# Attention and feed-forward block: the keys of the first stage stored by four sequences instead of by 128 features

### Which function is being tuned?

```python
def _L0_xattn_ref(query, key_in, value, mask, w_q, b_q, w_k, b_k, w_v, b_v, w_out, b_out):
    q = _split_heads(query @ w_q.T + b_q)
    k = _split_heads(key_in @ w_k.T + b_k)
    v = _split_heads(value @ w_v.T + b_v)
    scores = jnp.einsum('bhqd,bhkd->bhqk', q, k) / jnp.sqrt(jnp.float32(D_K))
    scores = jnp.where(mask == 0, jnp.float32(-1000000000.0), scores)
    attn = jax.nn.softmax(scores, axis=-1)
    out = jnp.einsum('bhqk,bhkd->bhqd', attn, v)
    out = out.transpose(0, 2, 1, 3).reshape(query.shape[0], -1, D_MODEL)
    return out @ w_out.T + b_out

x = x + _L0_xattn_ref(_layernorm(x), ctx_1024, ctx_1024, mask, w_q, b_q, w_k, b_k, w_v, b_v, w_out, b_out)
x = x + _L0_ffn_ref(_layernorm(x), ...)
```

### Which lines change?

Two `k_out` buffers take the place of three, and each holds a whole chunk (four sequences, both parts, four groups of features) in the order of `k_kept_dram`. ScalarE and VectorE write their 308 columns into it as four pieces of 77. One store for a chunk takes the place of eight, with runs of 2 x 4 x 77 numbers (2464 bytes) in place of 77. ScalarE waits for a buffer once in a chunk, from the third chunk on.

```diff
-    NKO = 3
+    NKO = 2
...
-        k_out = [sb(f"k_out{i}", [P, 2, CHUNK], F32R) for i in range(NKO)]
+        k_out = [sb(f"k_out{i}", [P, CHUNK_B, 2, KT, KEYS], F32R) for i in range(NKO)]
...
-            for n in range(NK):
-                c, g = n // KT, n % KT
-                sp.wait_ge(k_lo, n + 1)
-                for part in (HI, LO):
-                    sp.dma_start(
-                        k_dram[c * CHUNK_B:(c + 1) * CHUNK_B, :, part, g, :].rearrange("b p k -> p b k").bitcast(F32),
-                        k_out[n % NKO][:, part, :].rearrange("p (b k) -> p b k", k=KEYS).bitcast(F32),
-                    ).then_inc(k_kept[n % NKO], 16)
+            for c in range(NC):
+                sp.wait_ge(k_lo, c * KT + KT)
+                sp.dma_start(
+                    k_dram[c * CHUNK_B:(c + 1) * CHUNK_B].rearrange("b p t g k -> p b (t g k)").bitcast(F32),
+                    k_out[c % NKO][:, :, :, :, :].rearrange("p b t g k -> p b (t g k)").bitcast(F32),
+                ).then_inc(k_kept[c % NKO], 16)
...
-                if n >= NKO:
-                    act.wait_ge(k_kept[n % NKO], 32 * (n // NKO))
-                nc.scalar.activation(k_out[n % NKO][:, HI, :], bank[n % NB][:, 0:CHUNK], ACT.Identity,
+                if g == 0 and c >= NKO:
+                    act.wait_ge(k_kept[c % NKO], 16 * (c // NKO))
+                nc.scalar.activation(k_out[c % NKO][:, :, HI, g, :],
+                                     bank[n % NB][:, 0:CHUNK].rearrange("p (b k) -> p b k", k=KEYS), ACT.Identity,
                                      bias=bk[:, g:g + 1]).then_inc(k_hi, 1)
...
                 nc.vector.scalar_tensor_tensor(
-                    out=k_out[n % NKO][:, LO, :], in0=bank[n % NB][:, 0:CHUNK], scalar=bk[:, g:g + 1],
-                    in1=k_out[n % NKO][:, HI, :].bitcast(F32), op0=ALU.add, op1=ALU.subtract).then_inc(k_lo, 1)
+                    out=k_out[c % NKO][:, :, LO, g, :],
+                    in0=bank[n % NB][:, 0:CHUNK].rearrange("p (b k) -> p b k", k=KEYS), scalar=bk[:, g:g + 1],
+                    in1=k_out[c % NKO][:, :, HI, g, :].bitcast(F32), op0=ALU.add, op1=ALU.subtract).then_inc(k_lo, 1)
```

More of the change, by code:

```diff
@@ L289, in _ @@
             for i in range(NKO):
-                sp.wait_ge(k_kept[i], 32 * len(range(i, NK, NKO)))
+                sp.wait_ge(k_kept[i], 16 * len(range(i, NC, NKO)))
             for i in range(NVO):
@@ L358, in _ @@
             for n in range(NK):
-                g = n % KT
+                c, g = n // KT, n % KT
                 dve.wait_ge(k_hi, n + 1)
                 nc.vector.scalar_tensor_tensor(
-                    out=k_out[n % NKO][:, LO, :], in0=bank[n % NB][:, 0:CHUNK], scalar=bk[:, g:g + 1],
-                    in1=k_out[n % NKO][:, HI, :].bitcast(F32), op0=ALU.add, op1=ALU.subtract).then_inc(k_lo, 1)
+                    out=k_out[c % NKO][:, :, LO, g, :],
+                    in0=bank[n % NB][:, 0:CHUNK].rearrange("p (b k) -> p b k", k=KEYS), scalar=bk[:, g:g + 1],
+                    in1=k_out[c % NKO][:, :, HI, g, :].bitcast(F32), op0=ALU.add, op1=ALU.subtract).then_inc(k_lo, 1)
                 if n in (4, 8):
```

### What did one profiled run look like?

One profiled execution on the slowest core, in us unless ns is written; L12 is line 12 of the kernel. 1 busy time (PEld: TensorE's weight loads), 2 busy tenths in 40 slices (PEclk: granted clock), 3 DMA queues, 4 the chain that ended last, 5 costly groups with the idle time before them and its releaser, 6 DMA issues.

```text
span 2055.4 us, 34129 instructions
## 1 busy us (share of the span) xinstructions
PE 1897.8 (92%) x9080; PEld 1543.9 (75%) x9080; DVE 1615.5 (79%) x2357; ACT 1424.8 (69%) x2952; POOL 1206.3 (59%) x1021
## 2 busy tenths in 40 slices
PE   6677999999999999978999999999999999999998
PEld 6566777777777777856777877777777777777776
DVE  3486878777888887744888888888888888888887
ACT  3266666666767676645787768777877787777775
POOL 1033444444444444445787768777877787787776
PEclk9898999999999999998999999999999999999999
DMA  9823333333333333248001100110111011101100
GB/s 217 183 53 94 109 110 109 108 109 108 108 109 113 108 108 108 91 161 328 35 23 42 42 12 31 41 42 1 41 42 41 1 41 41 42 0 41 42 21 21
DMA packets 155114, 158.32 MB, mean 77 GB/s; under 512 B 89760, under 2 KB 102304, under 8 KB 152944
## 3 DMA queue, kind: packets, MB, share of 16 engines
q1 hardware_dynamic: 154992, 157.07, 25.9%
HBM read 96.61 MB, written 60.42 MB: 76 GB/s over the span
## 4 chain that ended last, share of the span: by engine, by line
PE 37%; POOL 7%; ACT 4%; issue 4%; DVE 1%; POOLq 0%; ACTq 0%; DVEq 0%
PE g_bank L1638 7%; PE g_bank L1641 7%; PE z_bank L1669 7%; PE z_bank L1666 7%; PE s_bank L1651 6%; POOL a L1402 3%; POOL z_sum L1414 2%; PE g_bank L1611 1%; ACT y L1460 1%; PE g_bank L1681 1%; POOL rstds L1210 1%; ACT h L1224 1%; DVE y L1547 1%; ACT z_part L1477 1%; ACT y L1469 1%
## 5 line engine op out<-in xcount | busy, mean ns | idle before, releaser
L1547 DVE SCALAR_TENSOR_TENSOR y<-g_bank,s_col,y 128x512 f32<-128x512 f32 x768 | 575.8, 750 | 177.6 <-ACT y L1460 132.6
L1402 POOL TENSOR_TENSOR a<-y,a 128x512 fp32r<-128x512 f32 x256 | 332.4, 1298 | 195.3 <-ACT y L1469 182.6
L1414 POOL TENSOR_TENSOR z_sum<-z_sum,z_part 128x512 f32<-128x512 f32 x320 | 412.0, 1302 | 50.6 <-ACT z_part L1477 49.7
L1638 PE MATMUL g_bank<-hT,w 128*128 128x512 f32 x1024 | 406.4, 397 | 5.2 <-POOL hT L1394 5.0
L1641 PE MATMUL g_bank<-hT,w 128*128 128x512 f32 x1024 | 405.8, 396 | 0.0
L1666 PE MATMUL z_bank<-a,w 128*128 128x512 f32 x768 | 312.1, 406 | 0.0
L1477 ACT ACTIVATE z_part<-z_bank,s_col 128x512 f32<-128x512 f32 x320 | 210.0, 687 | 146.8 <-PE z_bank L1669 145.9
L633 POOL TENSOR_TENSOR prob<-prob,inv 128x1232 f32<-128x1232 f32 x64 | 144.1, 2252 | 278.6 <-DVE inv L895 278.6
L1669 PE MATMUL z_bank<-a,w 128*128 128x512 f32 x768 | 303.2, 395 | 0.0
L1562 DVE SCALAR_TENSOR_TENSOR z_sum<-z_bank,s_col,z_sum 128x512 f32<-128x512 f32 x400 | 283.5, 742 | 3.6 <-PE z_bank L1669 3.6
L750 ACT ACTIVATE prob<-prob,neg_peak 128x77 f32<-128x77 f32 x1024 | 274.7, 355 | 2.2 <-DVE neg_peak L887 2.2
(11 more groups left out here) (105 smaller groups left out, 3073.1 us busy)
## 6 DMA issues: line engine op xcount, KB each, us to landing
x_sb<-in_x SPq DMA_DIRECT2D x16, 1024.0 KB, 7.8
w_kept_dram<-made SPq DMA_DIRECT2D x16, 1024.0 KB, 5.0
res<-in_x SPq DMA_DIRECT2D x64, 256.0 KB, 5.7
x_kept_dram<-res SPq DMA_DIRECT2D x64, 256.0 KB, 2.0
x<-x_kept_dram SPq DMA_DIRECT2D x16, 1024.0 KB, 5.2
out_x<-x SPq DMA_DIRECT2D x64, 256.0 KB, 2.3
w<-w_kept_dram SPq DMA_DIRECT2D x16, 576.0 KB, 13.2
codes<-in_fc_q SPq DMA_DIRECT2D x32, 256.0 KB, 5.3
```

Source lines behind the costliest of these rows:

```text
L1402: nc.gpsimd.tensor_tensor(a[:, f % 2, LO, :], y[:, f % 2, :], a[:, f % 2, HI, :].bitcast(F32), ALU.subtract).then_inc(a_lo, 1)
L1414: nc.gpsimd.tensor_tensor(z_sum[:, c + 1, :], z_sum[:, c + 1, :], z_part[part_of(f, c)][:, :], ALU.add).then_inc(z_added, 1)
L1547: nc.vector.scalar_tensor_tensor(out=y[:, f % 2, :], in0=g_bank[k][:, :], scalar=s1_col[:, k, f:f + 1], in1=y[:, f % 2, :], op0=ALU.mult, ...
L1638: nc.tensor.matmul(g_bank[k][:, :], w[f][:, hi], hT[par][:, HI, k, :], start=True, stop=False)
```

### How fast was the old version?

| what | value |
|---|---|
| median of three executions | 2054.98 us |
| the profiled execution: time, span | 2057.38 us, 2055.4 us |
| TensorE busy over the span | 1897.8 us (92%) |
| ScalarE before `k_out` (L325), waiting for stores out of `k_out`, in the first 190 us | 34.7 us, 11 times |
| VectorE before `k_out` (L361), waiting for ScalarE, in the first 190 us | 31.8 us, 10 times |
| TensorE before key groups (L396) and value rows (L408), waiting for `k_out` (L361) | 4.2 us and 3.0 us |
| TensorE before attention's first matmul (L992), after the last value row | 13.5 us, once |

### What did the forecast say?

The prediction took the first stage to be bound by key stores, and by TensorE once their drain is gone. Saving 14 us, plus perhaps a microsecond through the clock, it summed 2055 - 15 = 2040 us, range 2031 to 2047.

### Did it help?

Run time went up by 0.99%.

The changed kernel takes 2071.45 us, median of four executions (2069.31 to 2076.41), against 2052.14 us for the kernel before in the same comparison (2045.84 to 2056.96). The ratio is 1.0099 with a 95% interval of 1.0063 to 1.0135: about 19 us slower. The profiled execution has a span of 2067.2 us, 11.8 us more than that of before; the profiled execution of before took 2057.38 us, more than its median, and that of after 2069.31 us, less than its median, so the two profiles differ by less than the medians do.

What follows compares the result with a forecast made beforehand.

Steps and rivals of the forecast that it cites:

- key stores of 308-byte runs hold up ScalarE: First stage: key stores, not TensorE, set its time; DMA is fully busy at 104 GB/s and ScalarE waits for buffers.
- runs of 2464 bytes would land about as fast per byte as the value stores: Key stores, first stage: value stores land 512 KB in 2.7 us, so longer key rows were scaled from that by size.
- attention would then start near 77.2 us: End of the first stage: last low part near 72.6 us plus 4.6 us, so attention starts at about 77.2, not 91.25.
- A 1232 KB chunk: Key stores, first stage: one chunk needs about 6.5 us; chunk 0 lands at about 33 to 36 us, chunk 1 by about 42.
- The saving: First stage: attention starts 14 us sooner.
- TensorE's last value row: TensorE, first stage: ten value rows at 2.9 us each after the key groups, ending at about 70.5 us.
- the key groups: TensorE, first stage: 1.85 us each; eleven done at 32.16 us, five more end at 41.4 us.
- The close of the stage: First stage, after the last low part: the last store and the change of stage cost 4.6 us, as before.
- a shorter gap of TensorE and its clock: TensorE: the shorter gap may add a microsecond of saving through the clock.
- all of it on the path, since the stages do not overlap: From first stage to the kernel's end: the whole 14 us saved counts in the total time.
- The strongest rival that was named: Key stores: 4.93 MB drain until about 78 us, attention starts near 95, total 2059 us; only chance given: slower 0.02.

### Why was the prediction wrong?

The forecast was 2040 us, with a range of 2031 to 2047; the measured time is 2071.45 us against 2052.14 us before.

**The first stage was read rightly.** The forecast said that key stores of 308-byte runs hold up ScalarE, that runs of 2464 bytes would land about as fast per byte as the value stores, and that attention would then start near 77.2 us instead of 91.25 us. It started at 73.92 us. A 1232 KB chunk landed in 6.1 us, where 6.5 us was forecast. The saving was forecast as 14 us and is 17.3 us. The forecast took TensorE's last value row to end at 70.5 us, and it ended at 68.0: ten rows took 27.9 us and not 29, and the key groups ended at 40.26 us and not 41.4. The close of the stage took 3.8 us (70.14 to 73.92) and not 4.6. The forecast added 1 us for a shorter gap of TensorE and its clock: the gap ahead of attention's first matmul fell from 13.5 to 6.1 us, and what that alone is worth no run shows.

**The step that failed is the sentence after it:** that the 14 us were "all of it on the path, since the stages do not overlap". That all of it reaches the end needs the rest of the program to run as before; a change of attention's length was put at nothing, since in the source the diff ends with the first stage. Attention took 870.7 us instead of 840.25 us, and that 30.4 us is the measured outcome: 17.3 us won, 30.4 us lost, 1.3 us won in the feed-forward stage, 11.8 us of difference between the two profiled spans.

**The main cause of the slowdown is the place of attention's loop in ScalarE's program.** With two waits for a store instead of thirteen, ScalarE's program is eleven instructions shorter ahead of that loop, which begins at instruction 320 instead of 331. From there on, each of the five returns to the loop's head leaves ScalarE idle for 6.2 us (31.2 us in all, none before), and 28 instruction packets are fetched between 240 and 800 us instead of 4. VectorE and TensorE wait behind it; one such gap left TensorE idle for 6.61 us. Eleven waits that hold nothing up, added to the changed kernel ahead of the loop, bring it to 2035.63 us, inside the forecast's range: no such gap, 4 packets, attention at 838.8 us. The kernel before with 117 instructions added ahead of the loop, which then begins at 448, 128 places behind 320, gets five gaps of 31.3 us in all and takes 2092.65 us against 2056.91 us, with its old stores. With eleven instructions added behind the loop the changed kernel keeps its gaps (32.5 us). So the stores and the place can be had one without the other, and they act separately: with the loop at its old place the new stores save 21.3 us (2056.91 to 2035.63), and with the old stores the bad place costs 35.7 us (2056.91 to 2092.65).

The Trainium skill, "Runtime: NRT & Kernel Launch", section "Instruction fetch mechanics", bears on this: an engine's instruction memory is small, it is filled in sequence, and a taken branch to a target that is no longer held forces a fetch and a stall. The traces agree in kind: five returns, five gaps of 6.2 us, and the added packets beside them. They differ in size: the Trainium skill's page has blocks of 16 KiB, and the packets of the queue in which the refetching shows are 8.2 KB on average (0.75 MB in 91). As an estimate from that page of the Trainium skill, which gives 512 instructions for 32 KiB, such a packet holds 128 instructions. A loop of 276 then covers three packets or four, depending on where it begins, and the eleven places could be the step between them. The gaps at 320 and again at 448, 128 places on, fit this. But counted from the built program's first instruction, the loop covers three packets from 320 and from 331 alike, so the packets would have to begin elsewhere. Where they begin, and how many the engine holds, no run here measured: that the place decides is shown, why these places is not.

**The strongest rival that was named was wrong too:** that rows of 2464 bytes would move no faster than the 104 GB/s of the short ones, and the kernel would take 2059 us. Its time lay nearer, but by luck: a chunk of 1232 KB landed in 6.1 us, and at 104 GB/s it would have taken about 12. A rival of the sort that came true, a wait taken out that moves later code, was not considered, and its 30 us were given no place in the range.

Attention grows by 30.4 us with the new stores and by 36.8 us with the old ones, for gaps of the same length. TensorE's waits for VectorE at the line that the gaps reach grow alike, from 62.4 us to 89.7 and 90.7 us. The rest goes with TensorE's clock: over attention's stretch the clock records show the lower level, 1.2 GHz, for 55 us in the kernel before, 78 us in the changed one and 89 us in the one with the old stores and the added instructions. In that last one TensorE is busy 757.8 us rather than the changed kernel's 752.5 us for the same matmuls. Why its clock is low for longer stays open.

### What carries over to other kernels?

After any change that adds or drops instructions, waits too, compare the stages that the diff doesn't touch, and first the returns of runtime loops: an idle time put down to issue at the first instruction of a body, as many times as the loop returns, with more packets in the instruction queue, points to code that is fetched again. A few idle instructions ahead of the loop move it, and a change's own worth is only known once the loop stands where it stood: here 2071.45 us became 2035.63 us. Gathering short rows was worth it here: with runs of 2464 bytes in place of 308 the keys no longer fill DMA, and the first stage ends 17.3 us sooner.

### What did the runs show of the hardware that was not expected?

A satisfied wait can have a cost that isn't its own time: eleven of them, or their lack, moved a loop's start and with it the program's time by about 36 us.

A gap of ScalarE also costs TensorE some of its clock. The stage table of the kernel after around one return (columns as in the stage table above):

```profile
408.00:414.70 6.70, 6.30 (x37) 5.08 (x37) 4.88 (x8) 3.12 (x6) 2.25 (x1) 1.00 0.11 40
414.70:420.90 6.20, 1.01 (x8) 0.76 (x6) 0.00 (x0) 0.00 (x1) 0.00 (x0) 0.81 0.84 260
420.90:427.00 6.10, 4.69 (x16) 3.90 (x17) 4.67 (x5) 4.55 (x15) 4.13 (x4) 0.63 1.06 335
427.00:440.00 13.00, 11.92 (x63) 10.00 (x62) 11.33 (x14) 8.49 (x25) 4.00 (x3) 1.00 0.31 57
```

The granted clock (third from the end of a row) is 1.00 (2.4 GHz) ahead of the gap. Within the gap, where TensorE is busy for 1.01 of 6.20 us, it falls to the lower level of 1.2 GHz, and it is full again from 427 us on. A row cut to the stretch between shows the lower level throughout:

```profile
418.70:425.30 6.60, 2.99 (x9) 2.54 (x10) 3.42 (x5) 4.37 (x15) 2.98 (x4) 0.50 0.99 340
```

So TensorE works its first 3 us after this gap (422.31 to 425.30) at half clock. The clock records of the trace show such a stretch of 6.8 us, from within the gap on, at each of the five returns.
